# Batch 1's ctx column sums moved from Pool to VectorE, and the third scale group's bound combined earlier, in a gated cross-attention and FFN block

**Trace summary.** The page is one execution under the profiler, slowest core; times in us unless marked ns, Lnnn a source line. Parts: engine busy times, 40 slices in busy tenths (PEclk is TensorE's granted clock), DMA queues, the critical chain, the costliest instruction groups (busy, mean ns, idle before and its releaser), DMA issues.

```text
span 179.3 us, 2947 instructions
## 1 busy us (share of the span) xinstructions
PE 165.0 (92%) x1037; PEld 101.9 (57%) x1037; DVE 112.5 (63%) x286; ACT 95.2 (53%) x135; POOL 82.3 (46%) x116
## 2 busy tenths in 40 slices
PE   3879899999799999999979689999999999999992
PEld 4754444687386655756534235566566666566471
DVE  0899568799967969999459524559716406403403
ACT  2389896799977779986971012335341341300300
POOL 3474655760170082944999999507150230220220
PEclk9999999999999999999999978999999999999999
DMA  5999999999943009436304300060543603602003
GB/s 212 334 384 387 375 408 409 366 395 387 387 125 74 0 0 205 91 60 175 59 27 136 74 0 0 0 117 4 165 70 117 121 0 119 117 4 117 0 0 117
DMA packets 28542, 27.52 MB, mean 153 GB/s; under 512 B 19815, under 2 KB 21095, under 8 KB 28528
## 3 DMA queue, kind: packets, MB, share of 16 engines
q1 hardware_dynamic: 28514, 27.34, 49.2%
q10 hardware_dynamic: 14, 0.00, 0.0%
HBM read 18.42 MB, written 4.19 MB: 126 GB/s over the span
## 4 chain that ended last, share of the span: by engine, by line
PE 51%; DVE 17%; POOL 15%; ACT 7%; issue 6%; DMA 2%; DVEq 0%; POOLq 0%; ACTq 0%
PE bank L1264 13%; PE bank L1266 12%; PE bank L1265 12%; POOL colacc L516 9%; PE bank L1121 5%; DVE st L798 5%; ACT q2u L596 3%; DVE WTl L864 2%; PE bank L1221 2%; DVE xs L963 2%; DMA xs<-in_x_dram 2%; ACT q1u L588 2%; POOL xs L527 1%; POOL xs L539 1%; DVE xs L856 1%
## 5 line engine op out<-in xcount | busy, mean ns | idle before, releaser
L1264 PE MATMUL bank<-WTh,lnT 128*128 128x384 f16 (+3 forms) x192 | 63.0, 328 | 0.2 <-DVE WTl L864 0.2
L1265 PE MATMUL bank<-WTl,lnT 128*128 128x384 f16 (+3 forms) x192 | 62.8, 327 | 0.0
L1266 PE MATMUL bank<-WTh,lnT 128*128 128x384 f16 (+3 forms) x192 | 62.8, 327 | 0.0
L539 POOL TENSOR_TENSOR xs<-xs,tb 128x1024 f32<-128x1024 f32 x8 | 18.9, 2357 | 35.6 <-ACT xs L613 35.6
L1121 PE MATMUL bank<-q,q1T 128*128 128x512 bf16 x128 | 31.9, 395 | 1.4 <-DVE xs L963 1.1
L1264 PEld LDWEIGHTS bank<-WTh,lnT 128*128 128x128 f16 x192 | 18.8, 98 | 13.5 <-issue 1.7
L1266 PEld LDWEIGHTS bank<-WTh,lnT 128*128 128x128 f16 x192 | 18.8, 98 | 12.7
L1265 PEld LDWEIGHTS bank<-WTl,lnT 128*128 128x128 f16 x192 | 18.8, 98 | 10.8
L798 DVE BATCH_NORM_STATS2 st<-xs 128x6 f32<-128x512 f32 x32 | 20.9, 682 | 4.9 <-DMA xs<-in_x_dram 4.1
L1121 PEld LDWEIGHTS bank<-q,q1T 128*128 128x128 bf16 x128 | 12.3, 101 | 17.8 <-issue 4.4
L527 POOL TENSOR_TENSOR xs<-xs,colbc 128x512 f32<-128x512 f32 x16 | 19.9, 1268 | 5.2 <-ACT colbc L630 2.6
(11 more groups left out here) (126 smaller groups left out, 234.0 us busy)
## 6 DMA issues: line engine op xcount, KB each, us to landing
ring<-in_ctx_dram SPq DMA_DIRECT2D x16, 512.0 KB, 10.9
xs<-in_x_dram SPq DMA_DIRECT2D x8, 512.0 KB, 6.8
ring<-in_L_ffn_W_base_dram SPq DMA_DIRECT2D x8, 512.0 KB, 13.5
out_dram<-xs SPq DMA_DIRECT2D x7, 512.0 KB, 2.9
ring<-in_L_ffn_A_w_dram SPq DMA_DIRECT2D x1, 512.0 KB, 11.6
ring<-in_L_ffn_B_w_dram SPq DMA_DIRECT2D x1, 512.0 KB, 17.2
tb<-in_L_ffn_b_base_dram SPq DMA_DIRECT2D x1, 512.0 KB, 15.4
out_dram<-xs SPq DMA_DIRECT2D x2, 128.0 KB, 2.0
```

Of the source, the lines that this page charges most:

```text
L539: nc.gpsimd.tensor_tensor(xs[:, t, :], xs[:, t, :], tb[:, :], ALU.add).then_inc(xb_ready, 1)
L1264: mm(o, hi, wh, start=(k == 0), stop=False, skip_group_check=True)
L1265: mm(o, hi, wl, start=False, stop=False, skip_group_check=True)
L1266: ins = mm(o, lo, wh, start=False, stop=(k == KT - 1), skip_group_check=True)
```

**Timings so far.**

- median of 3 runs: 181.06 us (180.66 to 181.25)
- profiled execution: 181.32 us, span 179.3 us
- TensorE matmul (PE): 165.0 us busy, 92%
- VectorE (DVE): 112.5 us busy, 63%
- ScalarE (ACT): 95.2 us busy, 53%
- Pool: 82.3 us busy, 46%
- granted TensorE clock: 0.9 or more in 38 of 40 slices of the span; 0.7 and 0.8 in the slices from 103.1 to 112.1 us
- Pool's `colacc` additions on the chain that ended last: 9% of the span

**Reference program.**

```python
def reference(x, ctx, g_x, g_f, s1, z1, s2, z2, W_base, b_base, W_gate, W_thr, b_thr, A_w, B_w):
    q1 = fake_quant(layernorm(x), s1, z1)      # clip(round(v / s + z), 0, 255), then (q - z) * s
    q2 = fake_quant(ctx, s2, z2)
    x = x + tanh(g_x) * (q1 @ q2)
    xf = layernorm(x)
    base = xf @ W_base.T + b_base
    gate = softmax(xf @ W_gate.T)               # 8 experts
    thr = sigmoid(xf @ W_thr + b_thr) * 0.125
    w = where(gate >= thr, gate - thr, 0)
    w = w / sum(w)                              # 1 where the sum is 0
    moe = einsum(xf @ A_w.T, w, B_w) * 2.0      # rank 16 per expert
    return x + tanh(g_f) * (base + moe)
```

**Patch.** VectorE adds batch 1's chunks, both 512-column slices of a chunk in one 128x1024 addition, into an accumulator twice as wide; the first addition of a half takes two chunks. It does so ahead of and behind its last rounding of ctx and its low part of tile 3. TensorE adds the two halves of the accumulator in PSUM with a second matmul, and takes the first column sum one chunk later. In the scale chain, the third bound is combined after one low split instead of three, the cut stands after the second split, and the scales are made after the fourth instead of the fifth.

```diff
-        colacc = sb("colacc", [P, NH, H], FP16)
+        colacc = sb("colacc", [P, NH, 2, H], FP16)
@@ Pool
-            def sum_k(c):
-                b, h, k2 = c // CPB, c % CPB // CPH, c % CPH
-                rounded(pool, c)
-                tiles = [q2[:, 2 * k2 + i, h * H:(h + 1) * H] for i in range(2)]
-                if k2 == 0:
-                    nc.gpsimd.tensor_tensor(colacc[:, h, :], tiles[0], tiles[1], ALU.add).then_inc(col_added, 1)
-                    n_add[0] += 1
-                else:
-                    for tile in tiles:
-                        pool.wait_ge(col_added, n_add[0])
-                        nc.gpsimd.tensor_tensor(colacc[:, h, :], colacc[:, h, :], tile, ALU.add).then_inc(col_added, 1)
-                        n_add[0] += 1
...
                 if t == 0:
                     ln_coefs(0, MT)
-                    sum_k(CPB)
                     ln_coefs(0, MT + 1)
                 if t + 2 == A1_AFTER:
                     ln_coefs(0, MT + 2)
                     ln_coefs(0, MT + 3)
                     ln_coefs(1, 3)
-                    sum_k(CPB + 1)
-                    sum_k(CPB + 2)
-                if t + 1 == A1_AFTER:
-                    for c in range(CPB + 3, 2 * CPB):
-                        sum_k(c)
@@ VectorE
+            def sum_chunk(c):
+                h, k2 = c % CPB // CPH, c % CPH
+                rounded(dve, c)
+                acc = colacc[:, h, :, :]
+                other = q2[:, 0:2, h * H:(h + 1) * H] if k2 == 1 else acc
+                if n_add[0]:
+                    dve.wait_ge(col_added, n_add[0])
+                nc.vector.tensor_tensor(acc, other, q2[:, 2 * k2:2 * k2 + 2, h * H:(h + 1) * H],
+                                        ALU.add).then_inc(col_added, 1)
+                n_add[0] += 1
...
             ln_moments(1, 1)
-            for key in late[:3]:
+            split_lo(late[0])
+            bound_group(2)
+            split_lo(late[1])
+            cut_bounds(2)
+            for key in late[2:4]:
                 split_lo(key)
-            bound_group(2)
-            split_lo(late[3])
-            cut_bounds(2)
-            split_lo(late[4])
             make_scales(2)
-            split_lo(late[5])
+            for key in late[4:6]:
+                split_lo(key)
...
                 if t + 1 == A1_AFTER:
                     row_term(1)
+                    for c in range(CPB + 1, CPB + 4):
+                        sum_chunk(c)
                     round_ctx(CPB + 7)
                     natural_lo(MT - 1)
+                    for c in range(CPB + 5, CPB + 8):
+                        sum_chunk(c)
                     add_product(1, 0, 0)
@@ TensorE
             def column_sums(h):
                 pb = flip_bank(("cols", 1, h))
-                pe.wait_ge(col_added, (h + 1) * (KT - 1))
-                mm(pb[:, :], ones_h[:, :], colacc[:, h, :], start=True, stop=True).then_inc(flipped, 1)
+                pe.wait_ge(col_added, (h + 1) * (CPH - 1))
+                mm(pb[:, :], ones_h[:, :], colacc[:, h, 0, :], start=True, stop=False)
+                mm(pb[:, :], ones_h[:, :], colacc[:, h, 1, :], start=False, stop=True).then_inc(flipped, 1)
...
                 if t == A1_AFTER:
-                    first_half({1: lambda: column_sums(0)})
+                    first_half({2: lambda: column_sums(0)})
```

More of the change, by code:

```diff
@@ L501, in ln_coefs @@
                     nc.gpsimd.tensor_tensor(bias, c, scale, ALU.mult).then_inc(coefs[i], 1)
-            n_add = [0]
-            def sum_k(c):
-                b, h, k2 = c // CPB, c % CPB // CPH, c % CPH
-                rounded(pool, c)
-                tiles = [q2[:, 2 * k2 + i, h * H:(h + 1) * H] for i in range(2)]
-                if k2 == 0:
-                    nc.gpsimd.tensor_tensor(colacc[:, h, :], tiles[0], tiles[1], ALU.add).then_inc(col_added, 1)
-                    n_add[0] += 1
-                else:
-                    for tile in tiles:
-                        pool.wait_ge(col_added, n_add[0])
-                        nc.gpsimd.tensor_tensor(colacc[:, h, :], colacc[:, h, :], tile, ALU.add).then_inc(col_added, 1)
-                        n_add[0] += 1
             def add_columns(batch):
@@ L835, in round_ctx @@
                                         -CENTRE, None, ALU.add).then_inc(q2_ready, 1)
+            n_add = [0]
+            def sum_chunk(c):
[8 more added lines that the diff above has]
+                n_add[0] += 1
             def row_term(b):
```

**Outcome.**

| | before | after |
|---|---|---|
| median | 180.94 us | 176.80 us |
| span of the profiled execution | 179.3 us | 174.8 us |
| Pool busy | 82.3 us | 65.2 us |
| VectorE busy | 112.5 us | 115.6 us |

The account below looks back on a forecast made before the run. TensorE was taken to set the pace, three of its waits lying on the path to the end: 2.40 + 1.06 + 1.6 = 5.1 us free, 4.6 after costs. 181.06 - 4.6 + 0.3 = 176.8 us, between 175.5 and 178.4.

Parts of the forecast that it names:

- 4.6 us gained by the ctx sums: Batch 1's sums moved from Pool to VectorE: 5.1 us come free, 0.4 and some 0.2 go back, 4.6 us gained.
- 0.3 us lost by the scale order: Scale chain: TensorE's 1.22 us wait for the third bound turns up at the fifth weight split, 0.3 us later.
- 2.40 us of waiting for Pool: Batch 1's second column sum on TensorE waits for Pool's additions; moving them off Pool frees 2.40 us.
- 1.06 us for the finish: TensorE's wait for tile 2's finish, which stood 3.37 us behind Pool; the change frees 1.06 us.
- 1.6 us of low clock: The 16 products behind the second column sum take 5.30 us instead of 3.7 after idle time; 1.6 us comes free.
- the 0.4: Two more TensorE matmuls of the column sums take back 0.4 us of the gain.
- VectorE's additions: Six additions of 1024 columns on VectorE, 1.22 us each or nearer 0.7; its stretch ends between 96.5 and 99.6.
- The way that the time might have ended slower: VectorE's sums at 2.17 us each end near 106, tile 3 starts near 111.5, about 183.3 us; slower given 0.03.

**Why the sum came out right, and which of its steps was wrong.**

The forecast was 176.8 us, with 4.6 us gained by the ctx sums and 0.3 us lost by the scale order; the change takes the kernel from 180.94 to 176.80 us (ratio 0.9773, 0.9754 to 0.9791).

**The main cause is the end of Pool's queue.** Before, Pool's ctx sums ended at 103.8 us of the span, and TensorE got to the gate of tile 3 (its transpose of the experts' mixing weights `hw`) at 119.13:

```profile
95.54 8.24 POOL L516 TENSOR_TENSOR colacc<-colacc,q 128x512 f16<-128x512 f16 x6
117.94 0.35 DVE L948 SCALAR_TENSOR_TENSOR hw<-bank,gt 128x128 f32<-128x128 f32 x1
119.13 0.27 PE L1279 MATMUL bank<-idf,hw 128*128 128x128 f32 x1
```

After, VectorE's sums end near 97.4, Pool's column additions (the term by column, added to the rows of `x`) start at 98.26 and the gate is reached at 114.67:

```profile
98.26 3.73 POOL L511 TENSOR_TENSOR xs<-xs,colbc 128x512 f32<-128x512 f32 x3 [9.14 <-DVE xs L848]
113.73 0.35 DVE L940 SCALAR_TENSOR_TENSOR hw<-bank,gt 128x128 f32<-128x128 f32 x1
114.67 0.27 PE L1277 MATMUL bank<-idf,hw 128*128 128x128 f32 x1
```

The 4.46 us between the two gates are the whole difference of the two profiled executions: what follows takes 60.17 us before and 60.13 after. With the sums moved alone the kernel took 176.63 us (ratio 0.9751, 0.9720 to 0.9783); with only the second half's chunks moved, 177.46 us (0.9802). So the release of tile 2's finish (the last additions to its output, for which TensorE waited 1.06 us early in batch 1's product) is the smaller part, and the rest hangs on the second half.

**The step that failed: pricing the gain by TensorE's waits.** The forecast took three waits of TensorE for the path to the end, and added 2.40 us of waiting for Pool, 1.06 us for the finish and 1.6 us of low clock as if each could be had by itself. Two runs contradict it.

- With the second column sum taken after batch 1's last product, and Pool's sums as they were, the 2.40 us wait and the low clock both vanished and the time stayed: 180.93 us against 180.86 (ratio 0.9993, 0.9956 to 1.0030). TensorE waited later, 1.48 us for VectorE to take the last product out of its bank and 1.65 us for the gate's weights. Pool's late end reaches tile 3 a second time: column additions, tile 4's statistics and normalisation, VectorE's low part of tile 4, and only then tile 3's gate. TensorE's wait for Pool was a symptom; behind it stood a second chain from the same source, 0.84 us shorter in the profiled execution before (weights ready at 118.29, gate at 119.13).
- With TensorE kept busy by spare matmuls during the wait, the 16 matmuls behind it took 3.62 us in place of 5.30, but the way from batch 1's first product to the gate shortened by 0.75 us only (29.57 to 28.82), and the median was 180.86 us against 181.38 (ratio 0.9982, 0.9962 to 1.0002). So the clock's term of 1.6 us, taken alone, is worth 0.75: the second chain hides the rest.

**Why the sum still held.** The change shortens both chains at their root, since Pool has no sums left, so TensorE's stretch could shrink by all its waits: from tile 2's last matmul at 89.38 to the gate at 119.13 it is 29.75 us before, and 24.71 us after (89.96 to 114.67), 5.04 us less. The second chain, from that same matmul to the gate's weights, shrank by 4.79 us (118.29 before, 114.08 after), so it still ends 0.59 us ahead of TensorE. The forecast did not look at this chain; that it shrank by enough is luck. The sizes were near: from start to start of the matmuls the two waits cost some 1.2 and 2.6 us and the low clock 1.7, in all 5.5 where 5.1 was forecast, and two more matmuls take the 0.4 back. Tile 2 ends 0.58 us later after the change, about 0.25 us of it by the new order of the scale chain and the rest ahead of that chain already, which leaves the 4.46 us between the gates. The profiled execution before was one with the low clock. In others of the kernel before the clock stayed up, and in one set those took 0.75 us less at the median; a mix of both fits the smaller difference of the medians, 4.14 us.

**VectorE's additions were rightly bounded.** Between 0.7 and 1.22 us was forecast, 0.68 to 0.69 us was measured, so the six ended near 97.4, where 96.5 to 99.6 was forecast. VectorE's first move of a product out of its bank follows at once, and TensorE waited neither for that nor for a column sum. Pool took at least 1.15 us for 512 columns, so 2.3 us for as much as one of these. The Trainium skill, "VectorE: DVE Perf Modes", section "What auto-detection actually checks", says that an addition of two tensors gets two elements a cycle if every tensor is 16-bit with unit step. The trace agrees: 0.69 us here, against 1.22 us for 1024 columns of a subtraction with a 32-bit operand. The way that the time might have ended slower, additions at 2.17 us, was priced from a subtraction of tile 3 that ran beside Pool's sums; after the change Pool had nothing between 89.1 and 98.3, and that subtraction took 1.22 us.

**The scale order costs 0.25 us.** The forecast was that TensorE's wait for the third bound (the largest weight of the third group of columns, from which its scale is made), 1.22 us, only moves to the fifth weight split (VectorE's low part of a weight block), since VectorE is busy throughout and now makes the scales ahead of it. In the trace the wait stands there with 1.58 us, and from the first low split to the second piece of tile 0 it is 4.10 us, 3.85 before; 4.12 with the new order alone, on the kernel before. By the times that order alone gives 181.57 us against 181.38, ratio 1.0019 (0.9995 to 1.0044): no gain, and the loss is shown by the traces only. Five of its executions with a mean granted clock of 0.997 or more have a median of 181.10 us, ten such of the kernel before 180.8, which points the same way.

**What to carry to other kernels.**

A wait prices a change only if nothing else from the same source arrives just behind it: before adding up waits, follow the late engine's next instructions to where they come back to the busy engine. Work should leave an engine whose queue runs late altogether, rather than be waited for at another place; here taking the second column sum two products later moved the wait and brought nothing, and 17 us less on Pool brought 4.1. When a wait on one engine is removed by reordering another that has no gaps, look for the next thing which that engine owes: the wait is likely to turn up there.

**What the runs showed of the hardware.**

The same idle time of TensorE does not always lower its clock. In the profiled execution before, a wait of 2.40 us was followed by this (stretch, its length, busy time of PE, PEld, DVE, ACT and POOL, granted clock, DMA share, GB/s):

```profile
103.00:105.00 2.00, 1.07 (x5) 0.51 (x6) 0.00 (x0) 0.66 (x1) 2.00 (x3) 1.00 0.00 0
105.00:107.00 2.00, 2.00 (x7) 0.78 (x6) 0.31 (x1) 0.03 (x1) 2.00 (x3) 0.57 0.00 0
107.00:109.00 2.00, 2.00 (x7) 0.73 (x6) 1.27 (x3) 0.00 (x0) 2.00 (x3) 0.58 0.00 0
109.00:111.00 2.00, 2.00 (x14) 1.12 (x12) 1.56 (x5) 0.04 (x1) 1.78 (x4) 1.00 0.00 0
```

The granted clock of 0.57 and 0.58 is near the lower of its two levels (1.2 of 2.4 GHz) for most of 4 us. In the kernel before with only the order of the scale chain changed, and a wait of 2.39 us at the same place, the 16 matmuls took 3.61 us at a granted clock of 1.0. Of 23 executions of the kernel before in one set, 13 had a mean granted clock of 0.989 to 0.991 and a median of 181.55 us, and 10 had 0.997 or more and a median of 180.8 us: 0.75 us apart, what the trace gives. In the other set, on another chip, 5 of 13 had 0.990 or 0.991 and a median of 182.11 us, the other eight 180.68 us: 1.4 us apart, and why it is more there stays open. With TensorE kept busy through the wait, all 10 executions had 0.997 or more. What makes the difference from one execution to the next was not tried.
